# A block of cross and self attention on eight cores: one addition of VectorE and three transfers of SyncE change places

## The chip, the cores and the metric

The kernel runs on the eight cores of one Trainium2 chip, four on each of its two dies. The cores exchange nothing. The metric is the device time of one execution, in microseconds, of the slowest core.

## The reference

The input `x` has two batches of 1024 tokens with 256 features; a context of 64 tokens for each batch and a condition vector come with it. Two layers follow each other.

```python
# first layer: cross attention of x to the context, 16 heads of 16
xq, xkv = _ada_ln(x_q, t_vec, Wss_q, bss_q), _ada_ln(x_kv, t_vec, Wss_kv, bss_kv)
q, k, v = ...  # of xq and xkv
x = x_q + softmax(q @ k.T / sqrt(dh)) @ v @ Wp + bp
# second layer
xn = ada_ln(x, t_emb, ln1_g, ln1_b, aff1_w, aff1_b)
x = x + mha(xn, xn, xn, ...)      # self attention over 1024 tokens
x = x + mha(x, u, u, ...)         # cross attention to the context (the second use of it)
xn = ada_ln(x, t_emb, ln2_g, ln2_b, aff2_w, aff2_b)
x = x + gelu(xn @ ffn_w1 + ffn_b1) @ ffn_w2 + ffn_b2
```

## The kernel before

Each core holds one batch and owns 256 of its 1024 tokens. The first layer and the keys and values of the self attention are computed for all 1024 tokens, in two chunks c of 512 (`NC` = 2); the queries of the self attention, the second cross attention and the feed-forward part only for the core's own 256 (`OB` = 2 blocks of 128). The 16 heads of the self attention go in four groups g of four (`NG`, `HG`). Each engine has a program of its own, written out by hand, and the engines meet in semaphores.

**Keys and queries.** A number is held as a high and a low part, and a product of both is one matmul over 96 stacked rows. SyncE makes these stacks: `stack(c, groups, high, low)` issues for each group three transfers of 128 KB from `qkT` into `ka` (L283), one for each entry of `MOVED` = (0, 1, 0), each behind a wait for ScalarE's high or VectorE's low part. `queries(g)` does the same into `qm` (L303).

**Maxima.** The softmax needs the maximum over all 1024 keys for each query and head before the weights are computed. For group g there are 16 score units: eight (4 heads by 2 blocks) for each half c of the keys. A unit is one matmul into a PSUM bank (`sa_scores`, L701) and one reduction on VectorE (`sa_maximum`, L1138). Units, turned maxima and turned outputs share three banks in turn as "jobs": job j waits until job j - 3 is taken. When the 16 units of a group are reduced, VectorE joins the two halves (`sa_join_maxima`, L1144), TensorE turns them (`sa_turn_maxima`, L708), VectorE casts them into `maxT_g` (`sa_take_maxima`, L1151), and SyncE copies these 4 KB into row 96 of `qm` for the group (L320): the row of maxima. With it one matmul over 97 rows gives scores less their maximum (`sa_weights`, L715).

**Before the main loop.** The units run ahead of the weights. `FIRST` is 16 and `EARLY` is 24: units 0 to 16 run among the projections of keys and values, then the maxima of group 0 are turned, then `context_values(1)` on TensorE (L475) computes the values of the context for the second cross attention, then units 17 to 23. Filler matmuls (`keep_clock`, L573) stand between the late ones. On VectorE the order is: units 0 to 15, join, unit 16, cast, units 17 to 23 (here called the seven early maxima), and then `context_values(1)`, L1054, which adds a bias to the values in PSUM and writes `vtx`. The same addition for the first cross attention is made early in the kernel.

**The main loop.** It has 32 steps (`NG` by `TB` = 8). TensorE waits at its start for `ktx_step`, `vtx_step` = 2, `ones_in`, `v_taken` and for the row of maxima of group 0 (`sa_max_in`). A step is two weights (L715) and two score units (L701); every second step has the products with the values of two earlier steps (`sa_attend`, L725). ScalarE takes the exponentials (L1394). In step 4 of a group TensorE turns the maxima of the next one. GpSimd computes `vbd` from `vtx` (L420), adds a bias, and, when the rows of groups 0 and 1 have landed, loads the weights of the feed-forward part, `w_1` (L430) and `w_2` (L432), 1 MB each.

**SyncE's queue around the change.** After `queries(2)` and `queries(3)` a loop over g issues the stacks of group g + 2 for both chunks and then, behind a wait for the cast of group g, the row of maxima of group g.

Of the kernel before, what the change touches and what calls it, by code (L numbers as in the profile page):

```python
# [26 lines left out]
NC = L // CH  # L27
# [9 lines left out]
NG = H // HG  # L37
# [30 lines left out]
def build(nc, t, out):  # L68
    with ExitStack() as ctx:
# [3 lines left out]
        def sem(name):  # L73
            return ctx.enter_context(nc.semaphore(name))

        def sems(name, n=NC):
            return [sem(f"{name}_{k}") for k in range(n)]
# [79 lines left out]
        def bank(c, k):  # L157
# [26 lines left out]
        k_full, k_high, k_low, v_full, v_taken, v_ready = (  # L184
            sems("k_full"), sems("k_high"), sems("k_low"), sems("v_full"), sems("v_taken"), sem("v_ready"))
# [65 lines left out]
        def job_bank(job):  # L251
            return ps[:, J_BANKS[JOB[job] % len(J_BANKS)], :]
# [7 lines left out]
        @block.sync  # L260
        def _(sp):

            sp.dma_start(small[:], t["small"]).then_inc(const_in, 16)
            sp.dma_start(x_tok[:, 0:QB], t["x"][0]).then_inc(x_in[0], 16)
            sp.dma_start(w_ada[:, ADA_Q], t["w_ada"][ADA_Q]).then_inc(ada_in[ADA_Q], 16)
            sp.dma_start(w_q0[:], t["w_q0"]).then_inc(wq_in, 16)
            sp.dma_start(w_ada[:, ADA_KV], t["w_ada"][ADA_KV]).then_inc(ada_in[ADA_KV], 16)
            sp.dma_start(w_kv0[:], t["w_kv0"]).then_inc(kv0_in, 16)
            sp.dma_start(bc[:, 0, :], t["bc"][0:D].partition_broadcast(P)).then_inc(bv_in, 16)
            sp.dma_start(x_tok[:, QB:TB], t["x"][1]).then_inc(x_in[1], 16)  # L270
            sp.dma_start(w_ada[:, ADA_1], t["w_ada"][ADA_1]).then_inc(ada_in[ADA_1], 16)
            sp.dma_start(bc[:, 1:].rearrange("p a n -> p (a n)"),
                         t["bc"][D:].partition_broadcast(P)).then_inc(bc_in, 16)

            def stack(c, groups, high, low):

                for g in groups:
                    for part, ready in enumerate((high, low)):
                        sp.wait_ge(ready[c], DB)
                        for r, l in enumerate(MOVED):  # L280
                            if l == part:
                                tokens = slice(c * CH, (c + 1) * CH)
                                sp.dma_start(ka[r * PAIR:(r + 1) * PAIR, g * DB:(g + 1) * DB, tokens].bitcast(F32),  # L283
                                             qkT[g * PAIR:(g + 1) * PAIR, l, :, tokens].bitcast(F32)).then_inc(ka_in[c][g], 16)

            sp.wait_ge(fills_made, FILL_ROWS)
            sp.dma_start(ka[MAX_ROW:MAX_ROW + 1].bitcast(F32).rearrange("r a (q n) -> r (a q) n", n=NP * L // P),
                         ones[:]).then_inc(ones_in, 16)
            sp.dma_start(w_p0[:], t["w_p0"]).then_inc(wp_in, 16)  # L290
            sp.dma_start(w_sa[:], t["w_sa"]).then_inc(own_in, 16)
            stack(0, range(NG), q_high, q_low)
            sp.dma_start(w_ada[:, ADA_2], t["w_ada"][ADA_2]).then_inc(ada_in[ADA_2], 16)
            sp.dma_start(w_ca[:], t["w_ca"]).then_inc(own_in, 16)
            stack(1, range(NG), q_high, q_low)

            def queries(g):
                for part in range(2):
                    sp.wait_ge(q_masks[part], 2)  # L300
                    for r, l in enumerate(MET):
                        if l == part:
                            sp.dma_start(qm[r * PAIR:(r + 1) * PAIR, g].bitcast(F32),  # L303
                                         q_masked[g * PAIR:(g + 1) * PAIR, part]).then_inc(qm_in[g], 16)

            queries(0)
            stack(0, range(2), k_high, k_low)
            queries(1)
            stack(1, range(2), k_high, k_low)
            for g in range(2, NG):  # L310
                queries(g)

            for g in range(NG):
                if g + 2 < NG:
                    for c in range(NC):
                        stack(c, range(g + 2, g + 3), k_high, k_low)
                sp.wait_ge(sa_job_taken, JOB["maxima", g] + 1)
                to = qm[MAX_ROW:MAX_ROW + 1, g].bitcast(F32).rearrange("r e s (q n) -> r (e s q) n", n=P)
                sp.dma_start(to, maxT_g[0:UNITS, g % 2, :].bitcast(F32)).then_inc(sa_max_in[g % 2], 16)  # L320

            out_tok = out.rearrange("(n p) d -> p n d", p=P)
            for i in range(OB):
                sp.wait_ge(y_ready, i + 1)
                sp.dma_start(out_tok[:, i], x_tok[:, i]).then_inc(y_out, 16)
            sp.wait_ge(y_out, 16 * OB)
# [618 lines left out]
        def _(dve):  # L945
# [105 lines left out]
            def context_values(a):  # L1051
                dve.wait_ge(bv_in if a == 0 else bc_in, 16)
                dve.wait_ge(ctx_v_full, a + 1)
                nc.vector.tensor_tensor(vtx[:], ps[:, CTX_VALUE_BANK[a], CH - D:CH],  # L1054
                                        bc[:, BROAD.index(("L0_xcond_bv", "L1_xcond_ca_vb")[a])],
                                        ALU.add).then_inc(vtx_step, 1)
# [78 lines left out]
            def sa_maximum(u):  # L1135
                g, h, n = UNIT[u]
                dve.wait_ge(sa_job_full, JOB["scores", u] + 1)
                nc.vector.tensor_reduce(negmax_half[:, h, g, n:n + 1], job_bank(("scores", u)),  # L1138
                                        AX.X, ALU.max, negate=True).then_inc(sa_job_taken, 1)
# [7 lines left out]
            def sa_take_maxima(g):  # L1147
                dve.wait_ge(sa_job_full, JOB["maxima", g] + 1)
                if g >= 2:
                    dve.wait_ge(sa_max_in[g % 2], 16 * (g // 2))  # L1150
                nc.vector.tensor_copy(maxT_g[0:UNITS, g % 2, :],  # L1151
                                      job_bank(("maxima", g))[0:UNITS, 0:P]).then_inc(sa_job_taken, 1)
# [18 lines left out]
            sa_join_maxima(0)  # L1171
            sa_maximum(FIRST)
            sa_take_maxima(0)
            for u in range(FIRST + 1, EARLY):
                sa_maximum(u)
            context_values(1)
            for g in range(NG):
                for kb in range(TB):
                    for u in step_units(g * TB + kb):
# [315 lines left out]
```

## Time and profile before

| what | us |
|---|---|
| median of three runs | 190.78 (190.12 to 191.88) |
| the profiled execution | 189.95 |
| its span, slowest core (4) | 188.2 |
| spans of the eight cores | 185.5 to 188.2 |
| TensorE busy, core 4 | 174.3 |
| VectorE busy, core 4 | 110.7 |
| ScalarE busy, core 4 | 86.0 |
| GpSimd busy, core 4 | 41.4 |

The span is the time from the first to the last instruction on a core. Times of the rows are microseconds from the start of the span of the core named. Engines: PE is TensorE's matmul, DVE VectorE, ACT ScalarE, POOL GpSimd, SPq the issuing of transfers on SyncE; L12 is line 12 of the kernel.
### The profile page before, as it was taken

What the parts mean: (1) busy time and instruction counts of PE and PEld (TensorE: products, weight loads), DVE (VectorE), ACT (ScalarE), POOL (GpSimd) and SP (SyncE); (2) the same over time, 40 slices, a digit from 0 to 9 for tenths busy, and PEclk for the clock granted to TensorE, in tenths of its full rate; (3) what the DMA queues carried; (4) which work ended last, traced back from release to release, by engine and by line L of the source; (5) the groups of instructions that cost most, each with busy time, mean ns of one, the idle gap of its engine ahead of it and who ended that gap; (6) DMA issues with size and microseconds to landing.
All of it is one profiled execution on the core that took longest, in us unless ns stands there. A gap on an engine that the chain in (4) does not pass through costs nothing.

```text
span 188.2 us, 3091 instructions; the slowest of 8 cores (185.5 to 188.2 us)
## 1 busy us (share of the span) xinstructions
PE 174.3 (93%) x1184; PEld 117.4 (62%) x1184; DVE 110.7 (59%) x257; ACT 86.0 (46%) x178; POOL 41.4 (22%) x53
## 2 busy tenths in 40 slices
PE   6488979999999999999897999999899999999994
PEld 2154566666676785568655556556345578757994
DVE  3634996355344757578987777877610137294690
ACT  5004594704363227422304666747689523441730
POOL 1310669300000202017756010000400191005000
PEclk9958999999999999999997899999999999999999
DMA  5999677994000001668874614000000000000001
GB/s 87 296 276 345 241 170 170 343 220 107 0 0 3 0 2 28 156 155 195 200 168 108 226 25 199 2 4 0 0 4 0 2 5 0 0 0 3 0 0 56
DMA packets 7311, 17.86 MB, mean 95 GB/s; under 512 B 1440, under 2 KB 2048, under 8 KB 6784
## 3 DMA queue, kind: packets, MB, share of 16 engines
q1 hardware_dynamic: 6928, 15.50, 31.2%
q0 software_dynamic: 288, 2.10, 3.2%
q8 instruction: 9, 0.15, 0.3%
q10 hardware_dynamic: 80, 0.07, 0.1%
q14 instruction: 6, 0.05, 0.1%
HBM read 9.48 MB, written 0.26 MB: 52 GB/s over the span
## 4 chain that ended last, share of the span: by engine, by line
PE 79%; DVE 11%; DMA 4%; issue 2%; ACT 1%; SPq 0%; DVEq 0%
PE ps L715 8%; PE ps L701 8%; PE ps L725 8%; PE ps L488 6%; PE ps L500 6%; DMA w_ada<-in_w_ada 4%; PE ps L929 4%; DVE negmax_half L1138 4%; PE ps L556 4%; PE ps L565 4%; PE ps L573 3%; PE ps L939 3%; PE ps L482 2%; PE ps L546 2%; PE ps L529 2%
## 5 line engine op out<-in xcount | busy, mean ns | idle before, releaser
L1138 DVE TENSOR_REDUCE negmax_half<-ps 128x1 f32<-128x512 f32 x64 | 40.2, 682 | 11.7 <-PE ps L701 11.4
L1394 ACT ACTIVATE probs<-ps 128x512 f32<-128x512 f32 x64 | 33.5, 599 | 20.3 <-PE ps L715 20.0
L701 PE MATMUL ps<-ka,qm 96*128 96x512 f32 x64 | 24.7, 454 | 0.9 <-issue 0.4
L715 PE MATMUL ps<-qm,ka 97*128 97x512 f32 x64 | 22.4, 440 | 1.2 <-issue 1.2
L701 PEld LDWEIGHTS ps<-ka,qm 96*128 96x128 f32 x64 | 12.5, 197 | 8.2 <-DVE negmax_half L1138 5.0
L725 PE MATMUL ps<-probs,w_ada 128*32 128x256 f32 x256 | 17.1, 385 | 0.0
L334 POOL TENSOR_TENSOR rstd<-spread,minus_half 128x4 f32<-128x4 f32 (+1 forms) x6 | 5.2, 867 | 54.2 <-DVE spread L982 39.3
L715 PEld LDWEIGHTS ps<-qm,ka 97*128 97x128 f32 x64 | 11.1, 197 | 8.1 <-issue 4.9
L1280 ACT ACTIVATE probs<-ps 128x512 f32<-128x512 f32 x16 | 8.5, 598 | 13.2 <-PE ps L521 13.2
L1000 DVE TENSOR_REDUCE negmax<-ps 128x16 f32<-128x1024 f32 x8 | 9.7, 1224 | 6.4 <-PE ps L500 6.1
L500 PE MATMUL ps<-kbd,qkT 128*128 128x512 f32 x48 | 12.1, 397 | 1.4 <-DVE qkT L992 1.4
L500 PEld LDWEIGHTS ps<-kbd,qkT 128*128 128x128 f32 x48 | 8.7, 188 | 4.4 <-issue 2.7
L573 PE MATMUL ps<-ka,pick 96*128 96x512 f32 x34 | 11.4, 422 | 0.0
L725 PEld LDWEIGHTS ps<-probs,w_ada 128*32 128x32 f32 x256 | 6.7, 109 | 7.4 <-ACT probs L1394 3.0
L1270 ACT ACTIVATE qkT<-ps,small 128x512 fp32r<-128x512 f32 x8 | 5.5, 685 | 12.7 <-PE ps L488 12.7
L1157 DVE RECIPROCAL rec_g<-ps 128x8 f32<-128x8 f32 x4 | 0.8, 208 | 14.5 <-PE ps L734 14.5
L348 POOL TENSOR_TENSOR x_tok<-x_tok,bc 128x512 f32<-128x512 f32 (+1 forms) x5 | 8.5, 1704 | 0.9 <-DVE w_kv L1233 0.5
L1264 ACT ACTIVATE xT<-ps,ada_b,ada_a 128x512 f32<-128x512 f32 x8 | 5.9, 772 | 5.7 <-PE ps L482 5.6
L580 PE MATMUL ps<-xT 128*128 128x512 f32 x8 | 6.8, 977 | 1.4 <-DVE xT L1058 1.4
L565 PE MATMUL ps<-w_sa,xT 128*128 128x256 f32 x32 | 8.2, 382 | 0.0
L439 POOL TENSOR_TENSOR ka<-xh,qkT 128x2048 fp32r<-128x2048 f32 x1 | 4.6, 4584 | 15.4 <-PE ps L725 15.4
L409 POOL TENSOR_TENSOR w_ada<-w_ada,bc 128x256 f32<-128x256 f32 x8 | 5.7, 731 | 10.1 <-ACT w_ada L1291 10.1
(168 smaller groups left out, 307.6 us busy)
## 6 DMA issues: line engine op xcount, KB each, us to landing
ka<-qkT SPq DMA_DIRECT2D x48, 128.0 KB, 2.4
w_ada<-in_w_ada SPq DMA_DIRECT2D x4, 512.0 KB, 8.3
qm<-probs SPq DMA_DIRECT2D x12, 128.0 KB, 2.4
x_tok<-in_x SPq DMA_DIRECT2D x2, 512.0 KB, 8.5
w_sa<-in_w_sa SPq DMA_DIRECT2D x1, 1024.0 KB, 15.3
w_ca<-in_w_ca SPq DMA_DIRECT2D x1, 1024.0 KB, 6.3
xT<-in_w POOLq DMA_DIRECT2D x1, 1024.0 KB, 5.3
xh<-in_w POOLq DMA_DIRECT2D x1, 1024.0 KB, 5.2
```

What stands on the lines that cost most here:

```text
L348: nc.gpsimd.tensor_tensor(rows, rows, bc[:, BROAD.index(name)].unsqueeze(1).to_broadcast([P, n, D]), ALU.add).then_inc(done, 1)
L488: last = nc.tensor.matmul(bank(c, 2 + o), w[:, d, o * P:(o + 1) * P], xT[:, d, c * CH:(c + 1) * CH], start=(d == 0), stop=(d == DB - 1))
L500: last = nc.tensor.matmul(bank(c, i % 2 * 2 + d), qkT[:, l, d, at:at + P], kbd[:, 0, r, d, :], start=(k == 0), stop=(k == len(PRODUCTS) - 1))
L565: last = nc.tensor.matmul(ps[:, SA_VALUE_BANKS[c][i // 2], i % 2 * D:(i % 2 + 1) * D], xT[:, d, at:at + P], w_sa[:, 2, d, :], start=(d == ...
L573: nc.tensor.matmul(ps[:, k, :], pick[0:MAX_ROW, 0, :], ka[0:MAX_ROW, 0, 0:CH], start=True, stop=True)
L701: nc.tensor.matmul(job_bank(("scores", u)), qm[0:MAX_ROW, g, hp, s, i * P:(i + 1) * P], ka[0:MAX_ROW, 2 * g + s, h * CH:(h + 1) * CH], sta ...
L715: nc.tensor.matmul(ps[:, T_BANKS[u % len(T_BANKS)], :].rearrange("p (e n) -> p e n", e=2), ka[0:MAX_ROW + 1, 2 * g + s, kb * P:(kb + 1) * ...
L725: last = nc.tensor.matmul(ps[32 * j:32 * j + 32, PV_BANK, 0:OWN], v_grp[:, kb, g * HG + j, :], sa_probs[:, step % 4, j, :], start=(kb == 0 ...
L1000: nc.vector.tensor_reduce(negmax[:, c, i, :], ps[:, k:k + 2, :].rearrange("p d (h k) -> p (d h) k", k=LK), AX.X, ALU.max, negate=True).the ...
L1138: nc.vector.tensor_reduce(negmax_half[:, h, g, n:n + 1], job_bank(("scores", u)), AX.X, ALU.max, negate=True).then_inc(sa_job_taken, 1)
L1280: nc.scalar.activation(probs[:, p, :], ps[:, WEIGHT_BANKS[c][p], :], ACT.Exp, scale=SCALE).then_inc(exp_done[c], 1)
L1394: nc.scalar.activation(to, ps[:, T_BANKS[u % len(T_BANKS)], :], ACT.Exp, scale=SCALE).then_inc(sa_exp_done, 1)
```

## The change

It has two parts. In SyncE's loop, the three stack transfers of chunk 0 of group g + 2 stay ahead of the wait for the maxima of group g, and the three of chunk 1 are issued behind the row of maxima. This changes the queue in the rounds g = 0 and g = 1; the others issue no stacks. On VectorE the call `context_values(1)` moves from behind units 17 to 23 to ahead of them, right behind the cast. Nothing is added or removed.

```diff
@@ -313,11 +313,12 @@
 
             for g in range(NG):
                 if g + 2 < NG:
-                    for c in range(NC):
-                        stack(c, range(g + 2, g + 3), k_high, k_low)
+                    stack(0, range(g + 2, g + 3), k_high, k_low)
                 sp.wait_ge(sa_job_taken, JOB["maxima", g] + 1)
                 to = qm[MAX_ROW:MAX_ROW + 1, g].bitcast(F32).rearrange("r e s (q n) -> r (e s q) n", n=P)
                 sp.dma_start(to, maxT_g[0:UNITS, g % 2, :].bitcast(F32)).then_inc(sa_max_in[g % 2], 16)
+                if g + 2 < NG:
+                    stack(1, range(g + 2, g + 3), k_high, k_low)
 
             out_tok = out.rearrange("(n p) d -> p n d", p=P)
             for i in range(OB):
@@ -1171,9 +1172,9 @@
             sa_join_maxima(0)
             sa_maximum(FIRST)
             sa_take_maxima(0)
+            context_values(1)
             for u in range(FIRST + 1, EARLY):
                 sa_maximum(u)
-            context_values(1)
             for g in range(NG):
                 for kb in range(TB):
                     for u in step_units(g * TB + kb):
```

## Rows read from the trace of the kernel before

**Rows 1.** the page, parts 2 and 4: granted clock in 40 slices; chain by engine

```profile
PEclk9958999999999999999997899999999999999999
...
PE 79%; DVE 11%; DMA 4%; issue 2%; ACT 1%; SPq 0%; DVEq 0%
```

**Rows 2.** list of cores: span and mean granted clock, cores 1 and 4

```profile
core 1: 187.3 us, clock 1.000
...
core 4: 188.2 us, clock 0.973
```

**Rows 3.** chain of waits, core 4, about 100 us: start, length, what

```profile
94.21 0.87 PE ps L475 x4
...
98.39 0.47 PE ps L573 x2
98.86 1.20 issue
100.05 0.70 PE ps L715 x2
```

**Rows 4.** timeline, core 4: start, length, engine, line, tile, count, idle before

```profile
95.34 4.28 DVE L1138 TENSOR_REDUCE negmax_half<-ps 128x1 f32<-128x512 f32 x7 [0.76 <-PE ps L701]
...
98.22 0.63 PE L573 MATMUL ps<-ka,pick 96*128 96x512 f32 x2
...
99.54 0.41 DVE L1054 TENSOR_TENSOR vtx<-ps,bc 128x256 f32<-128x256 f32 x1
...
101.02 1.29 DVE L1138 TENSOR_REDUCE negmax_half<-ps 128x1 f32<-128x512 f32 x2 [1.07 <-PE ps L701]
```

**Rows 5.** timeline, core 1, VectorE and TensorE, the same place

```profile
99.55 0.41 DVE L1054 TENSOR_TENSOR vtx<-ps,bc 128x256 f32<-128x256 f32 x1
...
100.07 0.70 PE L715 MATMUL ps<-qm,ka 97*128 97x512 f32 x2 [1.20 <-issue]
...
104.60 1.07 PE L725 MATMUL ps<-probs,w_ada 128*32 128x256 f32 x16
```

**Rows 6.** timeline, core 7, VectorE and TensorE, the same place

```profile
97.40 0.41 DVE L1054 TENSOR_TENSOR vtx<-ps,bc 128x256 f32<-128x256 f32 x1
...
97.92 0.70 PE L715 MATMUL ps<-qm,ka 97*128 97x512 f32 x2 [1.20 <-issue]
```

**Rows 7.** timeline, core 4, VectorE, the first use of the same addition

```profile
24.27 0.41 DVE L1054 TENSOR_TENSOR vtx<-ps,bc 128x256 f32<-128x256 f32 x1
24.60 0.14 DVE L1026 TENSOR_TENSOR ss<-ps,small 128x4 f32<-128x4 f32 x1
```

**Rows 8.** timeline, core 4, TensorE, later in the main loop

```profile
105.48 1.07 PE L725 MATMUL ps<-probs,w_ada 128*32 128x256 f32 x16
...
127.47 0.62 PE L701 MATMUL ps<-ka,qm 96*128 96x512 f32 x2
```

**Rows 9.** timeline, core 4, SyncE's queue, the cast, GpSimd's queue

```profile
91.37 3.85 SPq L283 DMA_DIRECT2D ka<-qkT  x6
...
94.32 0.27 DVE L1151 CAST maxT_g<-ps 8x128 fp32r<-8x128 f32 x1
...
95.27 0.78 SPq L320 DMA_DIRECT2D qm<-maxT_g  x1
...
108.98 0.70 SPq L320 DMA_DIRECT2D qm<-maxT_g  x1
...
111.08 0.53 POOL L432 DMA_DIRECT2D xh<-in_w  x1 [7.86 <-DMA qm<-maxT_g]
```

**Rows 10.** stretches, cores 0, 7 (98 to 101 us), then cores 1, 4

```profile
98.00:101.00 3.00, 3.00 (x10) 2.37 (x10) 2.21 (x4) 2.13 (x5) 2.95 (x4) 0.67 0.37 87
...
98.00:101.00 3.00, 3.00 (x9) 2.40 (x10) 1.70 (x3) 2.17 (x4) 3.00 (x4) 0.62 0.33 80
...
101.00:104.00 3.00, 3.00 (x13) 1.76 (x11) 2.96 (x5) 2.94 (x7) 2.25 (x3) 1.00 0.27 53
...
101.00:104.00 3.00, 3.00 (x9) 2.28 (x9) 2.58 (x4) 2.38 (x6) 2.23 (x3) 0.52 0.29 59
```

## The prediction, made before the change was run

> **What bounds the kernel now.** I read the page first: of the chain that ended last TensorE holds 79% and VectorE 11% [rows 1], so time is won only where TensorE waits, or where its clock is low. The slices of the granted clock show one dip in the second half of the span, the digits 7 and 8 in the 22nd and 23rd of 40 slices of 4.7 us [rows 1]. That is 98.8 to 108.2 us, where the main loop of the self attention starts. The list of cores comes next: the slowest, core 4, has a span of 188.2 us, and core 1 has 187.3 us and a clock that never fell [rows 2].
>
> The chain of waits of core 4 then names the stall. The last filler matmuls (L573) are followed by 1.20 us of "issue" and then by the first weights of the main loop, L715 at 100.05 us [rows 3]. "Issue" says that no engine is named. Five waits stand there in the code: `ktx_step`, `vtx_step`, `ones_in`, `v_taken` and the row of maxima, `sa_max_in`. The timeline tells which came last. VectorE runs the seven early maxima back to back from 95.34 us, then `vtx` from 99.54 to 99.95 us, and L715 starts 0.10 us later [rows 4]. On core 1 it is 99.55 + 0.41 = 99.96 and L715 at 100.07 [rows 5], on core 7 97.81 and 97.92 [rows 6], and the other five cores show the same tenth. So `vtx` ends that wait on all eight cores.
>
> **The move of `vtx` ahead of the early maxima.** It removes 0.41 us of VectorE from the place where TensorE waits and adds it where VectorE was idle: ahead of the first early maximum there are 0.76 us of idle time [rows 4]. The values that `vtx` reads come out of L475, which ends at 94.21 + 0.87 = 95.08 us [rows 3]. `vtx` can start a few hundredths later, at 95.12. What it takes on the queue is the distance to the next instruction in its first use, 24.60 - 24.27 = 0.33 us [rows 7]. The first early maximum then starts at 95.45 instead of 95.34, 0.11 us late. Bounds: 0, if the slot is hidden whole, and 0.41, its full duration, if nothing overlaps. I take 0.11, since both ends of that working have a row.
>
> Behind the moved wait on `ctx_v_full` stand the seven early maxima, and behind those the scores (L701), which need their bank back, one per maximum at 4.28 / 7 = 0.61 us [rows 4]. So the 0.11 us is passed on to TensorE's last filler. GpSimd multiplies beside it (L354), as it did beside the first of these maxima without slowing them, so I add nothing for that.
>
> TensorE's last two fillers start at 98.22 and issue 0.47 / 2 = 0.23 us apart [rows 3, 4], so it is free at 98.68 us; with the shift, at 98.79. L715 starts there instead of at 100.05: **1.26 us** won, between 0.96 (shift of 0.41) and 1.37 (shift of 0).
>
> Is anything else late at 98.79? VectorE got its next maximum 101.02 - 100.05 = 0.97 us after L715 began [rows 3, 4]; that is now 99.76, and it ends the early ones near 99.54 + 0.11 = 99.65. It is no bound, by 0.11 us. ScalarE has been idle there. The rest of the loop follows in its old rhythm, so the 1.26 us reaches the end. That a shift at this point is not given back later is seen from cores 1 and 4: they differ by 105.48 - 104.60 = 0.88 us at the first L725 and by 188.2 - 187.3 = 0.9 us at the end [rows 2, 5, 8].
>
> GpSimd's `vbd` (L420) waits for `vtx` too, and behind it on GpSimd's queue stand an addition and the 1 MB load of `w_1` (L430). All of it comes forward by about 3 us, into the time of the stack transfers. Nothing of it is read before the main loop is over, so I count 0.
>
> **The row of maxima ahead of three stack transfers.** Before, SyncE issued six stack transfers from 91.37 to 95.22, then the row at 95.27 [rows 9]. The cast that the row waits for ended at 94.32 + 0.27 = 94.59. Now three transfers are done by 91.37 + 3.85 / 2 = 93.30, and the row goes out as the cast ends, some hundredths later: at about 94.62, 0.65 us earlier.
>
> When does it land? Nothing shows it for this row. For the next, issued at 108.98, GpSimd was released at 111.08, 2.10 us after issue [rows 9]; by that the row before landed at 97.37 and now lands at 96.72. The upper bound is that it was there when L715 started: 100.05 - 95.27 = 4.78 us, which gives 99.40 now. I take 2.10, the one landing of such a row that is seen. So this edit is worth **0**: TensorE's fillers hide it until 98.79. If that cover is gone, it is worth its 0.65 us.
>
> What moves behind it: the c = 1 transfers of group 2 start some 2.1 us later, at about 95.4 instead of 93.3, and are used in the ninth step of the loop, far behind. The three of group 3 now wait for the maxima of group 1 and go out after 108.98 + 0.70 = 109.68. Three take 1.93 us, and with 2.10 to land, as the row had, they are there at 113.7. The scores that read them start at 127.47 [rows 8]: 13.8 us to spare. Rows of groups 2 and 3 have no stack transfers ahead, before and after.
>
> **The clock.** With their first weights at the same time (100.05 and 100.07), core 4 reaches its first L725 at 105.48 and core 1 at 104.60: 5.43 against 4.53 us, so **0.90 us** is the price of the low clock [rows 3, 5, 8]. In the three microseconds from 101 core 4's granted clock was 0.52, so mostly the lower level of 1.2 GHz, where core 1 had 1.00, all of it 2.4 GHz [rows 10]. Six of the eight cores fell so, from core 0 (0.67 in 98 to 101 us) to core 7 (0.62) [rows 10]; cores 1 and 3 did not. The fall comes shortly behind the first L715, with the 1.20 us pause just before it, and ahead of that the thin rhythm of one score and one filler for each maximum. No other pause in this stretch is as long, and no core fell behind one of them. So I expect the fall to go with the pause. Bounds: 0 and 0.90 on the slowest core.
>
> The Trainium skill (TensorE: Matmul & The Clock Gate, Part 1) says that the gate counts freely and is not restarted by the kernel, so the same program turns at other points from one execution to the next. By that rule the trace agrees, cores 1 and 4 being alike up to 100 us and unlike after; and by it no fall is sure to go, which would leave 1.26 us alone.
>
> **The sum.** 1.26 + 0 + 0.90 = 2.16 us. Core 4: 188.2 - 2.16 = 186.0. Core 1: 187.3 - 1.26 = 186.0, equally late. The profiled execution took 189.95 us, 1.75 outside the slowest span, and would take 187.8. The median of the runs is 190.78, 0.83 over the profiled one; with the same difference it comes to 190.78 - 2.16 = **188.6 us**, 1.1% less.
>
> **Rivals.**
> - *The clock still falls* on one of the late cores, or falls now in the early maxima, where TensorE's pause for the first of them grows by 0.11 us. For it: the maxima still pace TensorE from 95.4 on. Against it: the longest pause is gone. Time: 190.78 - 1.26 = 189.5.
> - *The row takes over the wait.* If it lands near its upper bound, L715 starts at 99.40 and 0.65 us is won: 190.1 without the clock's part. For it: the row's landing is seen nowhere, and a full queue is ahead of it. Against it: 2.10 us in the next group, and the sum needs it only within 98.79 - 94.62 = 4.2 us of its issue.
> - *Nothing comes of it*: the 0.10 us behind `vtx` is chance, and another wait of the five ends as late. The time stays 190.8. Against it: eight cores with the same 0.10 us.
> - *Slower*: the group 3 transfers, now held until the maxima of group 1 are taken, come late for the scores at 127.47. They would cost something from a landing 13.8 us later than worked out; 1.9 + 1.26 = 3.2 us more than that eats the 1.26 and ends 1% slower, at 192.7. Nothing speaks for it but that SyncE's queue is now held by VectorE.
>
> **How the numbers follow.** Chances: forecast 0.52 (its own range 188.2 to 189.0), clock still falls 0.32, row takes over 0.07, nothing 0.05, slower 0.04. Range 188.1 to 190.1: it takes in the first three, with 0.05 for more than forecast left out below. About 1% is what a measurement of this kernel tells from no change: 188.87 us. Only the forecast lies past it, so faster 0.52; the next three make the same 0.44; slower 0.04.
>
> **What would show it.** The `vtx` row near 95.1 and no 1.2 us of idle ahead of L715, which starts about 1.3 us earlier against L708; L715 to the first L725 in 4.5 us on the late cores, with a clock of 1.00; the row's issue right behind the cast; three L283 transfers after the second L320. It would be wrong if L715 starts at a fixed distance from L320 (the row), or if a slice of low clock has moved rather than gone.

## The result, and the profile after

The changed kernel takes 187.82 us, the median of six runs: five lie between 187.56 and 188.41, and the sixth, in which two cores had a mean granted clock of 0.81 and 0.83, took 208.66 and is left out of the ratio. The kernel before has a median of 190.31 us over six runs, the three of the prediction and three more. The ratio is 0.9873, with an interval of 0.9836 to 0.991: 1.3% less, or 2.4 us. The forecast was 188.6 us in a range of 188.1 to 190.1, so the time lies just under the range.

The page of the slowest core, now core 1, part 2, and after it two lines of the list of cores. They answer to [rows 1] and [rows 2].

```profile
PEclk9958999999999999999999999999999999999999
```

```profile
core 1: 185.7 us, clock 0.982
...
core 4: 184.2 us, clock 0.999
```

The digits 7 and 8 in the second half of the clock's slices are gone. The 0.982 of core 1 comes from the 5 and the 8 in the third and fourth slice, long ahead of the change.

The timeline of core 1 has the place itself. Columns: start, length, engine, line, operation, tiles, count, and in brackets the idle time before. The change adds a line above most of the code, so L709 is L708 of before, L1055 `vtx` L1054, L716 the weights L715, L726 the first products L725, and L319 the row of maxima L320.

```profile
93.66 0.27 PE L709 MATMUL ps<-small,negmax_g 128*8 128x128 f32 x1 [0.70 <-DVE negmax_g L1145]
...
94.03 0.27 DVE L1152 CAST maxT_g<-ps 8x128 fp32r<-8x128 f32 x1
94.33 0.78 SPq L319 DMA_DIRECT2D qm<-maxT_g  x1
...
94.90 0.42 DVE L1055 TENSOR_TENSOR vtx<-ps,bc 128x256 f32<-128x256 f32 x1 [0.59 <-PE ps L476]
95.16 3.80 SPq L283 DMA_DIRECT2D ka<-qkT  x6
95.24 9.10 DVE L1139 TENSOR_REDUCE negmax_half<-ps 128x1 f32<-128x512 f32 x15
...
98.10 0.63 PE L574 MATMUL ps<-ka,pick 96*128 96x512 f32 x2
...
98.57 0.63 PE L716 MATMUL ps<-qm,ka 97*128 97x512 f32 x2
...
103.03 1.07 PE L726 MATMUL ps<-probs,w_ada 128*32 128x256 f32 x16
...
106.54 0.70 SPq L319 DMA_DIRECT2D qm<-maxT_g  x1
107.66 1.90 SPq L283 DMA_DIRECT2D ka<-qkT  x3
```

`vtx` now fills VectorE's idle time behind L476. VectorE then reduces fifteen units in a row, seven early ones and eight of the loop, where [rows 4] showed seven, `vtx` and 1.07 us of idle time. TensorE goes from its last filler to the first weights with no bracket of idle time, where the same row before carried 1.20 us. The chain of waits of core 1 says it too: it runs through `vtx` early, and no piece of "issue" stands ahead of the weights, as it did in [rows 3].

```profile
94.90 0.42 DVE vtx L1055
...
98.26 0.47 PE ps L574 x2
98.73 0.47 PE ps L716 x2
```

All starts below are taken from the timelines of the single cores, as distances behind the first turned maxima (L708), since that takes out when a core arrives there. It arrives anywhere from 91.0 to 94.6 us on nearly all cores, and the change has no part in that. The cores of one execution agree within 0.03 us where the table gives one value. Each row is one profiled execution of eight cores.

| kernel | `vtx` | row issued | weights | weights to first L725 | first L725 to end | cores whose clock fell |
|---|---|---|---|---|---|---|
| before | 5.60 | 1.10 to 1.36 | 6.11 to 6.12 | 4.53 (2 cores), 5.43 to 5.57 (6) | 82.7 to 82.8 | 6 |
| changed | 1.24 | 0.67 | 4.91 | 4.45 to 4.47 | 82.7 to 82.9 | 0 |
| `values_only` | 1.24 | 1.09 to 1.36 | 4.91 to 4.93 | 4.45 | 82.7 to 82.8 | 0 |
| `row_only` | 5.60 | 0.67 | 6.12 | 4.53 (4), 5.46 to 5.56 (4) | 82.7 to 82.8 | 4 |
| `fill_pause` | 5.60 | 1.09 to 1.34 | 6.12 | 4.54 | 82.7 to 82.8 | 0 |
| `row_last` | 1.24 | 5.25 to 5.59 | 7.30 to 7.67 | 5.56 to 6.85 | 82.7 to 83.0 | 8 |
| `add_twice` | 1.24 | 0.67 | 5.24 | 4.46 | 82.7 to 82.9 | 0 |
| `no_fillers` | 1.24 | 0.67 | 4.44 | 4.88 (5), 5.70 to 6.69 (3) | 82.7 to 83.2 | 3 |
| `early22` | 1.24 | 0.67 | 3.72 | 4.47 | 82.0 to 82.2 | 0 |
| `early22_late_vtx` | 4.40 | 1.1 to 1.34 | 4.92 | 4.54 (3), 5.44 to 6.97 (5) | 82.0 to 82.2 | 5 |
| `turn5` | 1.24 | 0.67 | 4.91 | 4.47 | 80.7 to 80.9 | 0 |
| `early20` | 1.24 | 0.67 | 2.66 to 2.72 | 4.54 | 84.8 to 85.1 | 0 |

### The profile page after: what moved, and what is told of

Same layout as the page of the kernel before. It is cut to its first block, busy times and chain, and to the rows that moved or that the text cites. A ratio compares the mean times of both kernels' runs of the same rounds, so it can differ in the third digit from the quotient of the medians.

```text
span 185.7 us, 3091 instructions; the slowest of 8 cores (183.3 to 185.7 us)
## 1 busy us (share of the span) xinstructions
PE 172.9 (93%) x1184; PEld 116.0 (62%) x1184; DVE 110.3 (59%) x257; ACT 85.9 (46%) x178; POOL 41.5 (22%) x53
## 4 chain that ended last, share of the span: by engine, by line
PE 80%; DVE 11%; DMA 4%; issue 2%; ACT 1%; SPq 0%; DVEq 0%
PE ps L726 8%; PE ps L702 8%; PE ps L716 8%; PE ps L489 6%; PE ps L501 6%; DMA w_ada<-in_w_ada 4%; PE ps L930 4%; PE ps L557 4%; DVE negmax_half L1139 4%; PE ps L566 4%; PE ps L574 3%; PE ps L940 3%; PE ps L483 2%; PE ps L547 2%; PE ps L530 2%; DVE w_q L1212 2%
## 5 line engine op out<-in xcount | busy, mean ns | idle before, releaser
L716 PE MATMUL ps<-qm,ka 97*128 97x512 f32 x64 | 21.5, 425 | 0.0
L702 PEld LDWEIGHTS ps<-ka,qm 96*128 96x128 f32 x64 | 12.0, 188 | 9.2 <-DVE negmax_half L1139 6.3
L726 PE MATMUL ps<-probs,w_ada 128*32 128x256 f32 x256 | 17.1, 385 | 0.0
L716 PEld LDWEIGHTS ps<-qm,ka 97*128 97x128 f32 x64 | 10.7, 189 | 6.3 <-issue 3.3
L726 PEld LDWEIGHTS ps<-probs,w_ada 128*32 128x32 f32 x256 | 6.7, 109 | 7.3 <-ACT probs L1395 3.0
```

What stands on the lines that cost most here:

```text
L702: nc.tensor.matmul(job_bank(("scores", u)), qm[0:MAX_ROW, g, hp, s, i * P:(i + 1) * P], ka[0:MAX_ROW, 2 * g + s, h * CH:(h + 1) * CH], sta ...
L716: nc.tensor.matmul(ps[:, T_BANKS[u % len(T_BANKS)], :].rearrange("p (e n) -> p e n", e=2), ka[0:MAX_ROW + 1, 2 * g + s, kb * P:(kb + 1) * ...
L726: last = nc.tensor.matmul(ps[32 * j:32 * j + 32, PV_BANK, 0:OWN], v_grp[:, kb, g * HG + j, :], sa_probs[:, step % 4, j, :], start=(kb == 0 ...
```

## The experiments

### One half of the change at a time

`values_only` keeps SyncE's order of before:

```diff
             sa_take_maxima(0)
+            context_values(1)
             for u in range(FIRST + 1, EARLY):
                 sa_maximum(u)
-            context_values(1)
```

> Only the move of vtx ahead of the seven early maxima; SyncE's order as before. Theory (the wait for vtx and the fall of the clock that goes with it are the whole gain): from the turned maxima (L708) to the first weights (L715) 4.9 us as in the changed kernel, against 6.1 before; from there to the first L725 4.5 us on all cores, clock 1.00; the row issued some 1.6 us behind the cast or as SyncE comes free, about 0.65 us later than in the changed kernel, and no cost of that: time ratio to before 0.987, the same as both parts. Rival (the row is nearly late): weights 0.65 us later than in the changed kernel, ratio 0.990.

Measured: ratio 0.988 (0.9838 to 0.9922). Its timeline on core 0:

```profile
94.19 0.27 PE L708 MATMUL ps<-small,negmax_g 128*8 128x128 f32 x1 [0.69 <-DVE negmax_g L1144]
...
95.43 0.42 DVE L1054 TENSOR_TENSOR vtx<-ps,bc 128x256 f32<-128x256 f32 x1 [0.60 <-PE ps L475]
...
95.52 0.77 SPq L320 DMA_DIRECT2D qm<-maxT_g  x1
...
99.10 0.63 PE L715 MATMUL ps<-qm,ka 97*128 97x512 f32 x2
```

The row goes out 1.33 us behind the turned maxima, 0.66 later than in the changed kernel (and 0.69 behind the end of the cast, not the 1.6 expected), and the weights start at 4.91, the same. So the row's 0.65 us was worth nothing in this kernel.

`row_only` is the other half:

```diff
                 if g + 2 < NG:
-                    for c in range(NC):
-                        stack(c, range(g + 2, g + 3), k_high, k_low)
+                    stack(0, range(g + 2, g + 3), k_high, k_low)
                 sp.wait_ge(sa_job_taken, JOB["maxima", g] + 1)
...
+                if g + 2 < NG:
+                    stack(1, range(g + 2, g + 3), k_high, k_low)
```

> Only the move of three stack transfers behind the row of maxima; VectorE's order as before. Theory: the row goes out 0.65 us earlier and nothing follows, since vtx still ends the wait: L708 to L715 6.1 us, ratio 1.00, clock falls on most cores as before. Rival (the row was part of the wait): L708 to L715 shorter than 6.1 us, ratio under 0.998.

Measured: ratio 0.9976 (0.9942 to 1.0009), which holds 1. On core 0:

```profile
92.12 0.78 SPq L319 DMA_DIRECT2D qm<-maxT_g  x1
...
97.05 0.41 DVE L1055 TENSOR_TENSOR vtx<-ps,bc 128x256 f32<-128x256 f32 x1
97.56 0.70 PE L716 MATMUL ps<-qm,ka 97*128 97x512 f32 x2 [1.21 <-issue]
```

The row is early and the weights still come a tenth behind `vtx`, with the pause of 1.2 us. The timed ratio lies under the 0.998 of the rival, but the distance from L709 to the weights is 6.12 us on all eight cores as before, so the rival's own mark did not come. What the ratio holds beyond that is within its interval. The profiled execution took 192.39 us, since core 6 came to its turned maxima only at 97.21; the distances behind them are as on the others.

`after_again` is the changed kernel once more, timed in the rounds of its halves.

> The changed kernel, both parts, timed in the same rounds as its halves: ratio to before 0.987, L709 to L716 4.91 us, L716 to L726 4.47 us, no fall of the clock near 100 us on any core. If the 0.3 us by which the gain was larger than worked out is real and not the difference of two medians, the ratio stays at or below 0.987; if it is a matter of the executions drawn, it lies between 0.987 and 0.990.

Measured: 188.0 us against 190.04, ratio 0.9869 (0.982 to 0.9918), and the same distances: 4.91 to 4.93, 4.45 to 4.47, no fall in the profiled execution. By the mark that was set, at or below 0.987, the 0.3 us would be real; but the interval holds both cases, and the two medians are only 2.04 us apart. So this run does not decide it.

### The pause without its wait

`fill_pause` is the kernel before with the pause filled; the wait for `vtx` stays:

```diff
-            keep_clock(1, T_BANKS[3])
+            keep_clock(6, T_BANKS[3])
             pe.wait_ge(ktx_step, 4)
             pe.wait_ge(vtx_step, 2)
```

> The kernel before with five more filler matmuls (1.15 us) in the place where TensorE waited for vtx; no wait is removed. Theory (the pause brings the clock down): L708 to L715 stays 6.1 us, but the clock stays at 1.00 near 100 us on all eight cores and L715 to L725 takes 4.5 us instead of 5.4: ratio 0.995, 0.9 us. Rival (the thin rhythm of the early maxima brings it down, the pause has no part): falls on most cores as before, ratio 1.00.

Measured: ratio 0.9951 (0.9916 to 0.9986), and no core fell. On core 2:

```profile
97.76 1.77 PE L573 MATMUL ps<-ka,pick 96*128 96x512 f32 x7
...
99.08 0.41 DVE L1054 TENSOR_TENSOR vtx<-ps,bc 128x256 f32<-128x256 f32 x1
99.60 0.70 PE L715 MATMUL ps<-qm,ka 97*128 97x512 f32 x2
...
104.14 1.07 PE L725 MATMUL ps<-probs,w_ada 128*32 128x256 f32 x16
```

From the weights to the first L725 it is 104.14 - 99.60 = 4.54 us, on all eight cores. That no fall came is not the luck of one execution: over the twelve timed ones no core of 96 had a mean granted clock below 0.98, while 37 of 176 cores had in 22 executions of the kernel before, timed beside them (the 23rd took 209.92 us and is not counted). This parts the two terms of the sum: the clock's 0.9 us goes with filling the pause alone, and the 1.2 us of the wait stays until `vtx` moves.

### Filling turned round

`no_fillers` is the changed kernel without the fillers of this stretch (they compute nothing that is used):

```diff
             for u in range(FIRST + 1, EARLY):
                 sa_scores(u)
-                if u > FIRST + 3:
-                    keep_clock(1, T_BANKS[3])
-            keep_clock(1, T_BANKS[3])
             pe.wait_ge(ktx_step, 4)
```

> The changed kernel without the five filler matmuls among and behind the units 17 to 23; the fillers compute nothing that is used. TensorE then has one score for each maximum and short pauses of about 0.35 us, but none of 1.2 us. Theory (the long pause is what brings the clock down, not the thin rhythm): clock 1.00 near 100 us on all cores, L716 to L726 4.5 us, weights up to 0.5 us earlier, the first L726 at the same place within 0.1 us, since VectorE sets the pace. Rival (a thin rhythm is enough): the clock falls on several cores, L716 to L726 above 5 us there.

Measured, in one execution: 189.28 us, and the clock fell on three cores of eight. The rival was right here. The time itself says little of it, since the slowest core, 7, did not fall but came to its turned maxima late, at 95.42. Core 5, timeline, then the stretch from 97 to 103 us (the clock is the third number from the end):

```profile
94.48 2.30 PE L702 MATMUL ps<-ka,qm 96*128 96x512 f32 x4 [0.48 <-DVE negmax_half L1136]
...
96.62 0.70 PE L716 MATMUL ps<-qm,ka 97*128 97x512 f32 x2
...
103.31 1.07 PE L726 MATMUL ps<-probs,w_ada 128*32 128x256 f32 x8
```

```profile
97.00:103.00 6.00, 6.00 (x16) 4.25 (x14) 4.79 (x9) 4.12 (x8) 1.15 (x2) 0.54 0.77 234
```

No pause of 1.2 us is near, the longest bracket on TensorE is the 0.48 us ahead of the fourth score, and yet the clock was 0.54, mostly at 1.2 GHz, and the way from the weights to the first L726 took 6.69 us instead of the 4.88 of this kernel's cores that did not fall. On the five cores that did not fall, the weights start 0.47 us earlier than in the changed kernel and the first L726 comes at 9.33 against 9.37 us: VectorE sets the pace, as expected. So a long pause is not needed for a fall; short gaps in a thin rhythm are enough, on some cores. The changed kernel keeps its clock with the pause gone and the fillers there, and it needs both: either one missing brought falls. What exactly brings the clock down is not shown beyond that.

### VectorE's queue ahead of the loop

`add_twice` makes the moved addition a second time, into a tile that is free:

```diff
             context_values(1)
+            nc.vector.tensor_tensor(ctx_hat[:], ps[:, CTX_VALUE_BANK[1], CH - D:CH],
+                                    bc[:, BROAD.index("L1_xcond_ca_vb")], ALU.add)
             for u in range(FIRST + 1, EARLY):
```

> The changed kernel with the moved addition made a second time into an unused tile, right behind the first, ahead of the seven early maxima. Theory (from there VectorE's queue sets TensorE's pace, nothing hides a further instruction): the weights (L716) start 0.33 us later than 4.91 behind L709, so 5.24, and the span behind the turned maxima grows by the same. Rival (the fillers or the first steps of the loop take it in): L709 to the first L726 stays at 9.37 us.

Measured, in one execution (188.07 us): weights at 5.24 and the first L726 at 9.70 instead of 9.37, on all cores. On core 1:

```profile
94.99 0.42 DVE L1055 TENSOR_TENSOR vtx<-ps,bc 128x256 f32<-128x256 f32 x1 [0.59 <-PE ps L476]
95.33 0.41 DVE L1176 TENSOR_TENSOR ctx_hat<-ps,bc 128x256 f32<-128x256 f32 x1
95.66 8.50 DVE L1139 TENSOR_REDUCE negmax_half<-ps 128x1 f32<-128x512 f32 x14
```

Each takes 0.33 to 0.34 us from start to start, and all of the second one reaches the path that sets the end. Only the first one is in part free, because VectorE waits for TensorE there: it made the early maxima 0.18 us late, not 0.34.

### How late the row may be

`row_last` is the changed kernel with all twelve stack transfers ahead of the first row:

```diff
-                if g + 2 < NG:
-                    stack(0, range(g + 2, g + 3), k_high, k_low)
+                if g == 0:
+                    for c in range(NC):
+                        stack(c, range(2, NG), k_high, k_low)
                 sp.wait_ge(sa_job_taken, JOB["maxima", g] + 1)
...
-                if g + 2 < NG:
-                    stack(1, range(g + 2, g + 3), k_high, k_low)
```

> The changed kernel, but with all twelve stack transfers of groups 2 and 3 ahead of the first row of maxima on SyncE's queue. The row is issued when SyncE comes free, about 5.1 us behind the turned maxima (L709) instead of 0.67, and now surely ends TensorE's wait, so its time to land under a full queue can be read: first weights (L716) less the row's issue. Theory: some 2.1 us as in the next group, so weights 7.2 us behind L709 instead of 4.91. Rival (a row behind stack transfers lands late, up to 4.78 us): 9 to 10 us.

Measured, in one execution: 192.6 us. On the slowest core, 7:

```profile
91.23 7.98 SPq L283 DMA_DIRECT2D ka<-qkT  x12
...
99.26 0.76 SPq L320 DMA_DIRECT2D qm<-maxT_g  x1
101.28 1.19 PE L715 MATMUL ps<-qm,ka 97*128 97x512 f32 x2 [2.23 <-DMA qm<-maxT_g]
```

Now the row is named as what TensorE waits for, 101.28 - 99.26 = 2.02 us behind its issue (1.99 to 2.12 on the eight cores), with twelve transfers ahead of it on the queue. The upper bound of 4.78 us was far too careful. The late row costs more than its 2.4 us of waiting: the clock fell on all eight cores, which the expectation had not, and the way to the first L725 became up to 6.85 us, 2.4 us more.

### What is late next

With `vtx` out of the way the loop could start earlier. `early22` runs two units fewer ahead of it, and must then turn the next maxima a step later:

```diff
-EARLY = FIRST + 8
+EARLY = FIRST + 6
-TURN_MAX, TURN_OUT = 4, 7
+TURN_MAX, TURN_OUT = 5, 7
```

> The changed kernel with two units fewer ahead of the main loop (EARLY is FIRST + 6 instead of FIRST + 8) and the maxima of the next group turned in step 5 instead of 4. The wait for vtx gone, the loop can start as soon as the row has landed, and the fillers' time is used by weights. Theory (TensorE bound from there): the weights start 1.2 us earlier, about 3.7 us behind the turned maxima, and the total falls by up to 1.2 us, ratio 0.981. Rival (VectorE's maxima still set the pace, 0.6 us each, and the later turn makes the next row late): no gain or a loss against the changed kernel, ratio 0.987 or above.

Measured: 185.89 us, ratio 0.9792 (0.9763 to 0.982). Of the 1.9 us beyond the changed kernel 1.2 are ahead of the first L726, as expected, and 0.7 behind it, which I had not. `turn5` takes the later turn alone:

```diff
-TURN_MAX, TURN_OUT = 4, 7
+TURN_MAX, TURN_OUT = 5, 7
```

> The changed kernel with the maxima of the next group turned in step 5 of a group instead of step 4, nothing else. It splits the version with two units fewer, which was 1.9 us per core better than the changed kernel: 1.2 us ahead of the first L726 and 0.7 us behind it. Theory (the later turn spares TensorE its 0.54 us wait for the last joined maxima): up to the first L726 as in the changed kernel, 9.37 us behind L709; from there to the end 82.1 instead of 82.7 us; ratio 0.984. Rival (the 0.7 us come from the two units that moved into the loop): end as before, 82.7, ratio 0.987.

Measured: 185.87 us against 190.6, ratio 0.9771 (0.973 to 0.9812). The part behind the first L726 shrinks by 2.0 us, from 82.7 to 80.7, three times what the theory had, and the rival had none. The timelines of TensorE on core 4, the changed kernel first, then `turn5`, show where:

```profile
101.40 1.07 PE L726 MATMUL ps<-probs,w_ada 128*32 128x256 f32 x16
...
103.44 0.28 PE L709 MATMUL ps<-small,negmax_g 128*8 128x128 f32 x1
...
105.18 1.07 PE L726 MATMUL ps<-probs,w_ada 128*32 128x256 f32 x16
...
130.46 0.27 PE L709 MATMUL ps<-small,negmax_g 128*8 128x128 f32 x1 [0.54 <-DVE negmax_g L1145]
```

```profile
101.98 1.07 PE L726 MATMUL ps<-probs,w_ada 128*32 128x256 f32 x16
...
105.15 1.07 PE L726 MATMUL ps<-probs,w_ada 128*32 128x256 f32 x16
106.15 0.27 PE L709 MATMUL ps<-small,negmax_g 128*8 128x128 f32 x1
...
130.70 0.27 PE L709 MATMUL ps<-small,negmax_g 128*8 128x128 f32 x1
```

With the turn in step 4 the two steps around it take 105.18 - 101.40 = 3.78 us, with the turn a step later 3.17; the same 0.6 us is saved at the second turn, and at the third the 0.54 us wait for the joined maxima goes, with 0.3 us more. At the first two turns TensorE does not wait for the join. The chain of waits of core 4 of the changed kernel shows what it waits for, and that of `turn5` has TensorE alone there:

```profile
103.13 0.25 PE ps L702
...
103.40 1.30 DVE negmax_half L1139 x2
...
104.75 0.50 PE ps L702
```

```profile
106.22 0.20 PE ps L709
106.42 0.47 PE ps L716 x2
```

The turned maxima are a job like the scores and share their three banks. In step 4 they stand between the scores of two steps, and a score behind them waits for VectorE's two reductions. In step 5 they stand right behind the products L726, which take 1.0 us; VectorE makes its two reductions in that time, from 105.26 to 106.54 in `turn5`. `early22` and `turn5` end alike (8.19 + 82.0 = 90.2 and 9.38 + 80.7 = 90.1 us behind L709): the two units saved ahead of the loop are paid back in it, where core 4 of `early22` again waits 0.73 us for the third join. Both beat the changed kernel by about 1%; the gain is the turn's.

`early20` goes further:

```diff
-EARLY = FIRST + 8
+EARLY = FIRST + 4
-TURN_MAX, TURN_OUT = 4, 7
+TURN_MAX, TURN_OUT = 6, 7
```

> The changed kernel with four units fewer ahead of the loop (EARLY is FIRST + 4) and the turn in step 6. Theory: the weights start as soon as the first row has landed, 0.67 + 2.1 = 2.8 us behind L709, another 0.9 us earlier; but the row of the next group, turned one step before it is needed, comes later than the step takes (it was used 3.6 us behind its turn at the earliest), so that TensorE waits about 1 us at each of three group borders: ratio 0.985 to 0.99, worse than with 22 units. Rival (the loop can wait that long, its steps being slower): ratio under 0.979.

Measured: 188.25 us, ratio 0.9896 (0.9863 to 0.993). On core 0:

```profile
92.42 0.78 SPq L319 DMA_DIRECT2D qm<-maxT_g  x1
...
94.40 0.70 PE L716 MATMUL ps<-qm,ka 97*128 97x512 f32 x2 [0.59 <-DMA qm<-maxT_g]
...
107.48 0.73 PE L716 MATMUL ps<-qm,ka 97*128 97x512 f32 x2 [0.50 <-DMA qm<-maxT_g]
```

Here the row is the wait, first at the start (landed 1.98 us after issue), then at the border to the next group, 0.50 us where about 1 was expected. The start of the loop is 2.2 us earlier than in the changed kernel, and the rest 2.2 us longer. The border is not all of that. The products around the first turn, in step 6, are as far apart as with the turn in step 4:

```profile
102.12 1.07 PE L726 MATMUL ps<-probs,w_ada 128*32 128x256 f32 x16
...
105.91 1.07 PE L726 MATMUL ps<-probs,w_ada 128*32 128x256 f32 x16
```

It is 3.79 us, against 3.17 in `turn5` and 104.05 - 100.87 = 3.18 on core 4 of `early22`, which turns in step 5 too. So what `turn5` gains at the first two turns does not come from turning later as such, but from a turn that stands right behind the products, as it does in step 5 and does not in steps 4 and 6.

`early22_late_vtx` has the settings of `early22` and the order of before on both queues. Its edit of the kernel before:

```diff
-EARLY = FIRST + 8
+EARLY = FIRST + 6
-TURN_MAX, TURN_OUT = 4, 7
+TURN_MAX, TURN_OUT = 5, 7
```

> The kernel before with the same two settings (EARLY is FIRST + 6, turn in step 5), but vtx behind the five early maxima that are left and SyncE's order of before. Theory (the addition at the end of the early maxima is what TensorE waits for, wherever that end is): vtx 4.39 us behind L708, weights at 4.90, a pause of 1.2 us with a falling clock on most cores; ratio about 0.990, and the move of vtx is worth its 1.2 us and the clock here too. Rival (with the loop started earlier the wait for vtx is hidden): weights 3.7 us behind L708, ratio 0.980.

Measured: ratio 0.9876 (0.9835 to 0.9918). On core 4:

```profile
93.28 0.27 PE L708 MATMUL ps<-small,negmax_g 128*8 128x128 f32 x1 [0.69 <-DVE negmax_g L1144]
...
97.68 0.41 DVE L1054 TENSOR_TENSOR vtx<-ps,bc 128x256 f32<-128x256 f32 x1
98.19 0.69 PE L715 MATMUL ps<-qm,ka 97*128 97x512 f32 x2 [1.21 <-issue]
```

The wait moves with `vtx`, its 1.21 us unchanged, and five cores fell. Against `early22` the order of VectorE is worth 4.92 - 3.72 = 1.20 us and the clock. SyncE's order differs too, but the row, issued at 1.1 to 1.34 and landed some 2.0 to 2.1 us later, is there before 3.72.

## Why the prediction was right or wrong

- **`vtx` ends the wait.** Right. `values_only` has the whole gain of 1.2 us, `row_only` none of it.
- **The slot of 0.33 us and the shift of 0.11.** The slot was exact (`add_twice`). The shift came to (95.24 - 93.66) - (95.34 - 93.94) = 0.18 us, since `vtx` started 1.24 us behind the turned maxima where 95.12 - 93.94 = 1.18 was worked out. The weights start at 4.91 us behind the turned maxima where 98.79 - 93.94 = 4.85 was forecast: 1.20 to 1.21 us won instead of 1.26.
- **The row worth nothing.** Right, and its landing in 2.10 us was 2.02 when it could be read. It keeps 4.91 - 0.67 - 2.02 = 2.2 us of cover. The rival in which it takes over is out. So are those in which nothing comes of the change or it costs time.
- **The clock's 0.90 us.** Right in size. The changed kernel needs 9.37 us from the turned maxima to the first L726, against 11.54 on core 4 before: 2.17 us, where the sum had 2.16. That it meets so well is luck in part: the wait gave 0.06 us less, the way behind it 0.07 more. `fill_pause` shows that without the pause the fall does not come in the kernel before. The reading behind it was too narrow: I took the thin rhythm to be harmless without the pause, and `no_fillers` fell on three cores without any. The rival "the clock still falls" had its 0.32 for a sound reason, and did not come about; nor did the case in which no fall is sure to go: over eleven timed executions of the changed kernel one core of 88 had a mean granted clock below 0.98 (0.973, and at which place is not known).
- **Nothing else late.** Right for the loop's first steps, which even lost another 0.06 us (4.53 to 4.47), VectorE now coming to them without a gap. GpSimd's work behind `vtx` moved forward and cost nothing: from the first L726 to the end it is 82.7 to 82.9 us, as before.
- **The group 3 transfers.** Right, harmless: they go out at 107.66, and the distance from the first L726 to the end did not grow.
- **The step that failed** is the last of the sum, "The median of the runs is 190.78, 0.83 over the profiled one; with the same difference it comes to 190.78 - 2.16 = **188.6 us**". The 0.83 us measured 0.26: the profiled execution of the changed kernel took 187.56 us, the median 187.82. The prediction took the median of three runs for the level. Three more runs had a median of 190.14 and brought it to 190.31, and later rounds had 190.04, 189.83 and 190.6. From 190.31 the 2.16 us lead to 188.15. The rest to 187.82, 0.33 us, is smaller than the half width of the ratio's interval (0.0037 of 190.31 is 0.70 us). Where it comes from stays open. Two things in the traces point its way. The slowest core came to its turned maxima at 93.94 us before and at 93.66 after, which the change has no part in. And core 4 had one of the cheaper falls: on cores 5 to 7 the way to the first L725 was 11.66 to 11.68 us, so 2.3 us are won there instead of 2.17.
- **The range** was wrong with it. Below the forecast it had 0.5 us, for a level that its own three runs gave only within 190.12 to 191.88; the lowest of them already leads to 190.12 - 2.16 = 187.96, outside the range. The bounds of the unknown costs were worked out above the forecast, where they were never reached, and the scatter of the level was not worked in below.

## What to carry to other kernels

When one engine waits behind a burst of another's work, look for small operations at the end of the burst that need not be there, and for an idle slot ahead of it; each such operation costs its slot once, or its full wait. Price a pause of TensorE twice, as the pause and as the clock behind it, and check how often over the cores the clock fell. And where two engines meet in the middle of a loop, try which step they meet in: here a turn right behind the products, where VectorE has had time to catch up, was worth 2.0 us, nearly as much as the change, and a turn one step later still (`early20`) lost 0.6 us of it again at the first turn.

## What the runs showed of the hardware that was not expected

- The clock fell on three cores of eight in a stretch where TensorE, once it had turned the maxima, never paused above 0.5 us (`no_fillers`), on four to six where one of 1.2 us was left (`before`, `row_only`, `early22_late_vtx`), on eight where one of over 2 us was (`row_last`), and on none where the pause was filled. The fall cost 0.9 to 1.0 us on the cores of the kernel before (5.43 to 5.57 against 4.53), and at worst 1.8 us on core 5 of `no_fillers` (6.69 against 4.88) and 2.4 us on core 5 of `early22_late_vtx` (6.97 against 4.54).
- A 4 KB row behind twelve transfers of 128 KB on the same queue landed as fast (2.02 us) as behind three (1.98) or on an idle queue ([rows 9], 2.10). What delays it is its issue on SyncE, which took 0.64 to 0.67 us for each transfer ahead (3.85 / 6 and 7.98 / 12).
- From the first L725 to the end the cores of one profiled kernel agree within about 0.3 us (0.5 in `no_fillers`; 82.7 to 82.8 in the kernel before), while their arrival at the turned maxima scatters over 3 us or so. In the traces most of the scatter of this kernel's time is made ahead of the main loop.
